# Routed expert results: an accumulating scatter into four sums replaced by a plain scatter to one row per token and rank, read back and added at the end

## The chip, the cores and the metric

The kernel runs on one core of a Trainium2 chip. The metric is the device time of one execution in microseconds (us), the median of three runs. The profile pages show one further execution with the hardware profiler on. Engines are named as in the profile: PE (matrix multiplies), PEld (its weight loads), DVE (VectorE), ACT (ScalarE), POOL (GpSimd), SP (SyncE, which issues most DMAs; its queue shows as SPq).

## The reference

A pre-norm decoder of two layers on x of 4 x 512 tokens x 256, in float32: six sublayers, each `x = x + f(layernorm(x), ...)`. The sixth, a mixture of experts, is what the change touches:

```python
masked = where(group_is_chosen, sigmoid(h @ gate_w.T) + gate_bias, 0)   # 32 experts, 4 of 8 groups
tki = top_k(masked, 8)[1]                                              # 8 experts a token
tkw = 2.5 * scores[tki] / scores[tki].sum(-1)
combine = (one_hot(tki, 32) * tkw[..., None]).sum(1)
g = silu(einsum('th,eih->tei', h, w_gate)); u = einsum('th,eih->tei', h, w_up)
routed = einsum('tei,ehi->th', g * u * combine[:, :, None], w_down)
x = x + routed + shared_expert(h)
```

So 2048 tokens go to 8 of 32 experts each: 16384 weighted rows of 256 values, eight of which are added to each token's row of x.

## The kernel before

The four batches of 512 tokens pass one after the other through six stages, in a loop of rounds: A (self-attention with a learned bias), B (cross-attention), C (a head-switching attention), D and E (self- and cross-attention of layer two) and F (the gate of the experts and the two shared experts). Each engine has its own program, and a barrier of all engines closes each stage. Behind the fourth round comes stage G, the routed experts of all 2048 tokens at once.

**Stage F** gates a batch. DVE finds the chosen experts (`f_rp`, L1327), counts tokens for each expert and writes into `xn` for each token a row of `ROW` = 290 values (1160 bytes): the normed x, the token's number, 32 weights and a pad. It also computes eight destinations a token (`slot`, L1351). Meanwhile POOL has one small power (L413) to do. PE fills the wait with multiplies of no use (L428). After F's barrier POOL issues 32 indirect DMAs (`to_slots`, L1360: 4 tiles of 128 tokens x 8 ranks), each of which scatters 128 rows into `slot_rows`, a table in DRAM in which every expert's tokens stand together. They run beside the next round's stage A, and those of the last round beside the start of G. SP stores x itself to the DRAM buffer `sums[0]` (L2198). In the last round SP also zeroes `sums[1..3]` after C and writes padding rows into `slot_rows` after E (L1409, L1412), and it loads the experts' weights into `g_W`: 25 during F, 7 more at G's start (L1400).

**Stage G** works on `NBLOCK` = 159 blocks of 128 rows, each of one expert. DVE first makes a table of which block is where (L1541 to L1568). Then for each block SP reads its place from the table and loads it (L1428, ring of 9); PE turns it (L1459), multiplies it by gate and up weights (L1467), turns the hidden values (L1476) and multiplies by the down weights (L1482); ACT copies and applies the sigmoid part; DVE multiplies (L1577), copies each row's token number (L1583) and writes the weighted result to a ring of `RY` = 24 blocks in `wbuf` (L1584, signal `y_up`). POOL (`g_pool`, L1447) sends each block with an indirect DMA that adds its rows to the tokens' rows in one of `NACC` = 4 buffers `sums`, after the add four blocks earlier into the same buffer has landed. At the end SP waits for all adds, reads the four sums back (16 loads of 512 KB, L1433), DVE adds them (three adds a batch, L1588 to L1590), and SP stores the output (L1436).

The order of the work is written out by hand: each engine runs its instructions in program order and waits on semaphores.

Of the kernel before, what the change touches and what calls it, by code (L numbers as in the profile page):

```python
# [229 lines left out]
def decoder(nc, io, out, rounds=B):  # L230
    ctx = ExitStack()
    with ctx:
# [38 lines left out]
        moeC = sb("moeC", [P, 3 * NE + 18 + NI])  # L271
# [916 lines left out]
        slot_rows = nc.dram_tensor("slot_rows", (NE * ROOM + P, ROW), F32, kind="Internal").ap()  # L1188
        sums = [nc.dram_tensor(f"sums{r}", (ROOM, DM), F32, kind="Internal").ap() for r in range(NACC)]
        padded, zeroed, experts_in = setup_loaded, setup_act, setup_dve  # L1190

        def f_mem(sb2):
# [103 lines left out]
        def f_dve(dve, ch, n, st):  # L1296
# [8 lines left out]
            key, weight = f2("key"), xn[:, :, DM + 1:DM + 1 + NE]  # L1305
            nc.vector.tensor_scalar(xn[:, :, DM], xn[:, :, DM], S * 1.0, None, ALU.add)
# [56 lines left out]
        RX, RT, RH, RY = 9, 3, 3, 24  # L1363
# [16 lines left out]
        MG["sum"] = MG["W"][:, :, :].rearrange("p e c -> p (e c)")[:, 0:NACC * NT * DM].rearrange("p (r t c) -> p r t c", r=NACC, t=NT)  # L1380
        MG["y"] = wbuf[:, :, :].rearrange("p a c -> p (a c)")[:, 0:RY * DM].rearrange("p (r c) -> p r c", r=RY)
        token = ctxT[:, 0, 0:RY].bitcast(U32)
# [3 lines left out]
                       *(f"added{r}" for r in range(NACC)), *(f"sums_in{q}" for q in range(B)), "summed", "stored")  # L1386
# [27 lines left out]
        def g_sp(sp):  # L1414
# [14 lines left out]
            for r in range(NACC):  # L1429
                sp.wait_ge(g(f"added{r}"), 16 * len(range(r, NBLOCK, NACC)))  # L1430
# [983 lines left out]
```

## Time and profile before

| | |
|---|---|
| median of 3 runs | 3895.63 us (3887.63 to 3898.33) |
| the profiled execution | 3894.2 us, of which the span 3892.5 us |
| mean clock granted to PE over the span | 0.961 of full speed |
| PE busy | 3448.8 us (89%) |
| DVE busy | 2415.2 us (62%) |
| ACT busy | 1803.4 us (46%) |
| POOL busy | 509.7 us (13%) |
| rounds (stages A to F, four times) | to about 3510 us |
| stage G | about 3510 to 3892 us |

The span runs from the first to the last instruction of the profiled execution; the 1.7 us around it are launch and end. Busy shares are averages over stages with different limits, so the sections below read stage by stage. An idle time in brackets behind a row names what the engine waited for last.

### The profile page before, as it was taken

The numbers are of one execution on the slowest core, as the hardware profiler recorded it, in microseconds if no ns is written. First come the engines' busy times: TensorE is split into PE (matmuls) and PEld (weight loads), VectorE is DVE, ScalarE is ACT, GpSimd is POOL, SyncE is SP. The second block draws the span as 40 slices with busy tenths as digits, with TensorE's granted clock in tenths as the row PEclk, the third lists the DMA queues.
The fourth block names the chain that finished last, engine by engine and source line by source line (L and its number), as shares of the span: only waits on it lengthen the run. The fifth ranks groups of instructions, "written<-read, shape, count | busy, mean of one in ns | idle before, by whom it ended". The sixth has DMA issues, their size and how long they took to land.

```text
span 3892.5 us, 62887 instructions
## 1 busy us (share of the span) xinstructions
PE 3448.8 (89%) x21953; PEld 1670.0 (43%) x21953; DVE 2415.2 (62%) x6385; ACT 1803.4 (46%) x3597; POOL 509.7 (13%) x451
## 2 busy tenths in 40 slices
PE   4999989997999989997999989997999889997992
PEld 2353445343353445343352445343352445344882
DVE  5568566854568576754568576853668576853553
ACT  1755544451755534451755434442755434442441
POOL 0000020003000020003000020003000020006885
PEclk9999999998999999998999999998999999997996
DMA  5413001314313001314313001214313201846997
GB/s 179 136 45 69 20 2 48 49 39 147 126 46 68 20 3 47 49 57 145 120 36 68 20 5 49 46 57 150 115 39 64 90 8 48 233 160 172 161 162 170
DMA packets 184288, 317.59 MB, mean 82 GB/s; under 512 B 29972, under 2 KB 139412, under 8 KB 178580
## 3 DMA queue, kind: packets, MB, share of 16 engines
q1 hardware_dynamic: 154920, 273.50, 25.2%
q0 software_dynamic: 29040, 39.86, 5.8%
q8 instruction: 187, 3.06, 0.3%
q14 instruction: 141, 1.16, 0.1%
HBM read 176.94 MB, written 116.70 MB: 75 GB/s over the span
## 4 chain that ended last, share of the span: by engine, by line
PE 67%; DVE 19%; ACT 4%; another core or an unknown queue 3%; issue 3%; SPq 1%; DMA 1%; PEldq 1%; POOL 0%; POOLq 0%; PEld 0%; DVEq 0%; ACTq 0%
PE ps L605 7%; PE ps L588 6%; PE ps L428 5%; DVE mx L771 5%; PE ps L532 4%; PE ps L1861 4%; PE ps L1467 3%; PE ps L593 3%; PE ps L1799 3%; PE ps L484 2%; PE ps L1782 2%; DVE ps L768 2%; PE ps L1482 2%; PE ps L1867 2%
## 5 line engine op out<-in xcount | busy, mean ns | idle before, releaser
L709 ACT ACTIVATE PT<-ps 128x512 f32<-128x512 f32 (+2 forms) x1280 | 643.8, 564 | 328.5 <-PE ps L593 174.7
L771 DVE TENSOR_REDUCE mx<-ps 128x1 f32<-128x512 f32 (+3 forms) x768 | 430.6, 617 | 79.4 <-PE ps L532 42.5
L588 PE MATMUL ps<-QS,KS 99*128 99x512 bf16 (+2 forms) x1280 | 419.6, 368 | 9.2 <-ACT PT L709 8.7
L532 PE MATMUL ps<-KS,QS 96*128 96x512 bf16 (+3 forms) x1280 | 392.2, 368 | 17.6 <-DVE mx L771 6.9
L768 DVE CUSTOM_DVE_ANT_0 ps<-ps,mneg 128x512 f32<-128x512 f32 x512 | 340.6, 717 | 82.3 <-PE ps L532 79.1
L406 POOL TENSOR_TENSOR rstd<-mv,half 128x4 f32<-128x4 f32 x20 | 20.3, 1015 | 2800.4 <-DVE mv L373 2800.4
L605 PE MATMUL ps<-PT,VP 128*32 128x512 f32 (+3 forms) x2560 | 373.7, 575 | 0.0
L428 PE MATMUL ps<-mneg,identb 128*128 128x512 bf16 x1240 | 327.8, 393 | 29.3 <-DVE a_fin L1976 10.9
L588 PEld LDWEIGHTS ps<-QS,KS 99*128 99x128 bf16 x1280 | 108.6, 97 | 393.3 <-ACT PT L709 236.4
L1447 POOL DMA_INDIRECT sums<-wbuf,ctxT x159 | 247.7, 1558 | 57.7 <-issue 36.0
L1976 DVE TENSOR_TENSOR a_fin<-a_fin,ps 128x512 f32<-128x512 f32 (+1 forms) x176 | 104.5, 635 | 208.6 <-PE ps L1841 207.3
L532 PEld LDWEIGHTS ps<-KS,QS 96*128 96x128 bf16 x1280 | 127.5, 100 | 223.0 <-DVE mx L771 73.0
L698 ACT ACTIVATE QS<-ps 3x512 bf16<-3x512 f32 x192 | 113.1, 589 | 225.6 <-PE ps L570 222.6
L1941 ACT ACTIVATE a_X<-ps,b1A 128x1024 f32<-128x1024 f32 (+2 forms) x152 | 169.2, 1156 | 72.1 <-PE ps L1805 71.5
L593 PE MATMUL ps<-mnegT,identb 128*128 128x512 bf16 x512 | 194.6, 380 | 0.0
L428 PEld LDWEIGHTS ps<-mneg,identb 128*128 128x128 bf16 x1240 | 118.5, 101 | 165.7 <-issue 29.8
L1917 ACT ACTIVATE a_fin<-ps 128x2048 f32<-128x2048 f32 (+1 forms) x64 | 79.2, 1237 | 216.4 <-remote 115.9
L1467 PE MATMUL ps<-g_W,g_xT 128*128 x636 | 167.6, 387 | 8.0 <-issue 8.0
L791 DVE RECIPROCAL rq<-ps 128x16 f32<-128x16 f32 x48 | 12.3, 257 | 224.8 <-PE ps L542 224.8
L1758 PE MATMUL ps<-wbuf,a_Y 128*128 128x512 f32 x256 | 137.7, 684 | 14.8 <-issue 13.3
L1929 ACT ACTIVATE a_fin<-a_fin,a_nm 128x512 f32<-128x512 f32 (+3 forms) x256 | 140.6, 550 | 2.2 <-DVE a_nm L1986 1.6
L1360 POOL DMA_INDIRECT slot_rows<-xn,slot x128 | 124.7, 974 | 79.8 <-remote 42.0
(332 smaller groups left out, 6024.4 us busy)
## 6 DMA issues: line engine op xcount, KB each, us to landing
slot_rows<-in_padrows SPq DMA_DIRECT2D x32, 725.0 KB, 19.7
scores<-a_fin SPq DMA_DIRECT2D x64, 256.0 KB
a_fin<-scores SPq DMA_DIRECT2D x32, 512.0 KB, 4.5
KS<-KP SPq DMA_DIRECT2D x240, 64.0 KB, 2.6
g_xb<-slot_rows SPq DMA_DIRECT2D x105, 145.0 KB
a_Y<-in_wA SPq DMA_DIRECT2D x4, 3072.0 KB, 13.3
scores<-a_fin SPq DMA_DIRECT2D x64, 192.0 KB, 2.9
a_fin<-scores SPq DMA_DIRECT2D x12, 1024.0 KB, 7.8
```

The lines of the kernel that those rows point to most:

```text
L428: nc.tensor.matmul(ps[:, bank, :], identb[:, :], mneg[:, 0, 0:BANK], start=True, stop=True)
L532: last = nc.tensor.matmul(o, m["QS"][0:KR, h, i * P:(i + 1) * P], m["KS"][0:KR, h, f:f + w], start=True, stop=not c.causal)
L588: last = nc.tensor.matmul(o, m["KS"][0:KST, h, j * P:(j + 1) * P], m["QS"][0:KST, h, q0:S], start=True, stop=plain)
L593: last = nc.tensor.matmul(o, identb[:, :], mnegT[:, j, :], start=False, stop=True)
L605: last = nc.tensor.matmul(ps[r:r + 32, 6, q0:S], m["VP"][:, j, h, :], m["PT"][:, mp % 2, j % 2, e, 0:S - q0], start=(j == 0), stop=(j == c ...
L709: nc.scalar.activation(m["PT"][:, mp % 2, j % 2, e, 0:w], ps[:, SLOTS + n % TURNED, 0:w], ACT.Exp, scale=HD ** -0.5).then_inc(g("exp"), 1)
L768: nc.vector.tensor_tensor_reduce(ps[:, k % SLOTS, 0:w], ps[:, k % SLOTS, 0:w], mneg[:, i, f:f + w], 1.0, NEG, ALU.add, ALU.max, m["mx"][:, ...
L771: nc.vector.tensor_reduce(m["mx"][:, h % 2, i, f // BANK:f // BANK + 1], ps[:, k % SLOTS, 0:w], AX.X, ALU.max, negate=True).then_inc(g("sl ...
L1447: nc.gpsimd.indirect_dma_start(out=sums[b % NACC], out_offset=bass.IndirectOffsetOnAxis(ap=token[:, b % RY:b % RY + 1], axis=0), in_=MG["y ...
L1467: last = nc.tensor.matmul(ps[:, 2 + b % 2, 0:2 * P], m["xT"][:, b % RT, k, :], m["W"][:, bass.ds(e, 1), 2 * P * k:2 * P * (k + 1)].rearran ...
L1861: last = nc.tensor.matmul(o, m["V"][:, j, h * AW:(h + 1) * AW], rhs, start=(j == 0), stop=(j == i), tile_position=(0, r))
L1941: nc.scalar.activation(m["hid"][k % 2][:, n * x:n * x + n, 0:w], ps[:, A_UP + n * x:A_UP + n * x + n, 0:w], ACT.Gelu, bias=b1A[:, 0:1]).th ...
```

## The change

The sums and their zeroing go. A DRAM table `parts` has one row of 256 values for each token and rank (16384 rows) and rows for padding; the result of a block's row goes to row 8 x token + rank with a plain indirect DMA, so no scatter waits for another. To know the row, F counts on POOL, for each token, which of its chosen experts comes first, second and so on (`f_pool`: a copy, five shifted adds, a subtraction and an add, each of 128 x 4 x 32 values) and writes 32 row numbers into `xn`. `ROW` grows from 290 to 320 values (1160 to 1280 bytes). Padding rows need destinations of their own, so the spare padding behind the table grows from 128 to 31 x 128 rows. x with the shared result goes to `x_kept_rows`, and SP loads it back (`kept`, 2 MB) at G's start, ahead of the first blocks. The ring of results shrinks from 24 to 8 blocks. At the end SP waits for all scatters, reads `parts` back in four loads of 4 MB into three buffers, and DVE adds eight rows and x for each token (eight adds a batch).

```diff
-ROW = DM + 1 + NE + 1
-NACC = 4
+ROW = DM + 2 * NE
...
+        def f_pool(pool, ch, n, st):
+            m = MF
+            to = [m["upto"][:, r, :, :] for r in range(2)]
+            half_e = NE // 2
+            nc.gpsimd.memset(m["upto"][:, :, :, 0:half_e], 0.0)
+            ch.link(nc.gpsimd.tensor_tensor(first_part[:, :], first_part[:, :], moeC[:, NE + 18 + NI:NE + 18 + 2 * NI], ALU.add))
+            next_pool(pool)
+            pool.wait_ge(sm["F", "chosen"], 1)
+            now, step = m["rp"][:, :, :], 1
+            ch.link(nc.gpsimd.tensor_copy(to[0][:, :, half_e:], m["rp"][:, :, :]))
+            for r, step in enumerate((1, 2, 4, 8, 16)):
+                a, b = to[r % 2], to[(r + 1) % 2]
+                ch.link(nc.gpsimd.tensor_tensor(b[:, :, half_e:], a[:, :, half_e:], a[:, :, half_e - step:half_e + NE - step], ALU.add))
+            ch.link(nc.gpsimd.tensor_tensor(b[:, :, half_e:], b[:, :, half_e:], m["rp"][:, :, :], ALU.subtract))
+            nc.gpsimd.tensor_tensor(xn[:, :, DM + NE:DM + 2 * NE], b[:, :, half_e:], spread(first_part[:, :], 2, [P, NI, NE]), ALU.add)
...
-        RX, RT, RH, RY = 9, 3, 3, 24
+        RX, RT, RH, RY, RB = 9, 3, 3, 8, 3
...
-            sp.dma_start(slot_rows[NE * ROOM:NE * ROOM + P, :], io["padrows"][0:P, :]).then_inc(padded, 16)
+            sp.dma_start(slot_rows[NE * ROOM:NE * ROOM + NSPARE * P, :], io["padtail"]).then_inc(padded, 16)
...
             sp.wait_ge(x_stored, 16)
+            sp.dma_start(m["kept"], x_kept_rows.rearrange("(t p) d -> p t d", p=P)).then_inc(g("kept_in"), 16)
             sp.wait_ge(g("tables"), 1)
...
-            for r in range(NACC):
-                sp.wait_ge(g(f"added{r}"), 16 * len(range(r, NBLOCK, NACC)))
+            for r in range(RY):
+                sp.wait_ge(g(f"part_out{r}"), 16 * len(range(r, NBLOCK, RY)))
+
+            def parts_back(q):
+                if q >= RB:
+                    sp.wait_ge(g("summed"), q - RB + 1)
+                sp.dma_start(m["back"][:, q % RB, :, :], parts[S * TOPK * q:S * TOPK * (q + 1), :].rearrange("(t p k) d -> p t (k d)", p=P, k=TOPK)).then_inc(g(f"parts_in{q}"), 16)
+
+            for q in range(RB):
+                parts_back(q)
             for q in range(B):
-                for r in range(NACC):
-                    sp.dma_start(m["sum"][:, r, NI * q:NI * (q + 1), :], sums[r][S * q:S * (q + 1), :].rearrange("(t p) d -> p t d", p=P)).then_inc(g(f"sums_in{q}"), 16)
-            for q in range(B):
+                if q + RB < B:
+                    parts_back(q + RB)
                 sp.wait_ge(g("summed"), q + 1)
-                sp.dma_start(out[q].rearrange("(t p) d -> p t d", p=P), m["sum"][:, 0, NI * q:NI * (q + 1), :]).then_inc(g("stored"), 16)
+                sp.dma_start(out[q].rearrange("(t p) d -> p t d", p=P), m["kept"][:, NI * q:NI * (q + 1), :]).then_inc(g("stored"), 16)
...
         def g_pool(pool):
-            pool.wait_ge(x_stored, 16)
-            pool.wait_ge(zeroed, 16 * NACC)
             for b in range(NBLOCK):
                 pool.wait_ge(g("y_up"), b + 1)
-                if b >= NACC:
-                    pool.wait_ge(g(f"added{b % NACC}"), 16 * (b // NACC))
-                nc.gpsimd.indirect_dma_start(out=sums[b % NACC], out_offset=bass.IndirectOffsetOnAxis(ap=token[:, b % RY:b % RY + 1], axis=0),
-                                             in_=MG["y"][:, b % RY, :], in_offset=None, compute_op=ALU.add).then_inc(g(f"added{b % NACC}"), 16)
+                nc.gpsimd.indirect_dma_start(out=parts, out_offset=bass.IndirectOffsetOnAxis(ap=part_row[:, b % RY:b % RY + 1], axis=0),
+                                             in_=MG["y"][:, b % RY, :], in_offset=None).then_inc(g(f"part_out{b % RY}"), 16)
...
                     if b >= RY:
-                        dve.wait_ge(g(f"added{b % NACC}"), 16 * (b // NACC - RY // NACC + 1))
+                        dve.wait_ge(g(f"part_out{b % RY}"), 16 * (b // RY))
                     dve.wait_ge(g("y_mm"), b + 1)
-                    nc.vector.tensor_copy(token[:, b % RY:b % RY + 1], x_block(b)[:, DM:DM + 1])
+                    nc.vector.tensor_copy(part_row[:, b % RY:b % RY + 1], x_block(b)[:, bass.ds(e + (DM + NE), 1)])
...
-                nc.vector.tensor_tensor(m["sum"][:, 2, tiles, :], m["sum"][:, 2, tiles, :], m["sum"][:, 3, tiles, :], ALU.add)
-                ch.link(nc.vector.tensor_tensor(m["sum"][:, 0, tiles, :], m["sum"][:, 0, tiles, :], m["sum"][:, 1, tiles, :], ALU.add))
-                nc.vector.tensor_tensor(m["sum"][:, 0, tiles, :], m["sum"][:, 0, tiles, :], m["sum"][:, 2, tiles, :], ALU.add).then_inc(g("summed"), 1)
+                for k in range(TOPK // 2):
+                    last = nc.vector.tensor_tensor(back[:, k, :, :], back[:, k, :, :], back[:, k + 4, :, :], ALU.add)
+                ch.link(last)
+                for k in range(2):
+                    last = nc.vector.tensor_tensor(back[:, k, :, :], back[:, k, :, :], back[:, k + 2, :, :], ALU.add)
+                ch.link(last)
+                ch.link(nc.vector.tensor_tensor(back[:, 0, :, :], back[:, 0, :, :], back[:, 1, :, :], ALU.add))
+                nc.vector.tensor_tensor(rows, rows, back[:, 0, :, :], ALU.add).then_inc(g("summed"), 1)
...
-                    if last and s == "C":
-                        zero_sums(sp)
```

POOL's program, from the end of a round's stage F to the block loop of G, stood so before (each row is a source line, an operation, the tile that it writes and those that it reads; x32 means that many in a row):

```order
L406 TENSOR_TENSOR rstd<-mv,half 128x4
L413 TENSOR_TENSOR rstd<-mv,half 128x4
L1360 DMA slot_rows<-xn,slot 69760x290 x32
L2214 REGISTER_ALU
L2214 COMPARE_AND_BRANCH
L1447 DMA sums<-wbuf,ctxT 2176x256 x159
```

and stands so now:

```order
L407 TENSOR_TENSOR rstd<-mv,half 128x4
L1359 MEMSET f_upto 128x8x16
L1360 TENSOR_TENSOR first_part<-first_part,moeC 128x4
L414 TENSOR_TENSOR rstd<-mv,half 128x4
L1364 COPY f_upto<-f_rp 128x4x32
L1367 TENSOR_TENSOR f_upto<-f_upto 128x4x32 x5
L1368 TENSOR_TENSOR f_upto<-f_upto,f_rp 128x4x32
L1369 TENSOR_TENSOR xn<-f_upto,first_part 128x4x32
L1378 DMA slot_rows<-xn,slot 73600x320 x32
L2236 REGISTER_ALU
L2236 COMPARE_AND_BRANCH
L1465 DMA parts<-wbuf,ctxT 24448x256 x159
```

Two instructions more stand ahead of the power in F and eight behind it, all in front of the barrier; the two runs of DMAs keep their places.

## Rows read from the trace of the kernel before

**Rows 1.** The page: span, two costliest groups (busy us, mean ns | idle before).

```profile
span 3892.5 us, 62887 instructions
...
L1447 POOL DMA_INDIRECT sums<-wbuf,ctxT x159 | 247.7, 1558 | 57.7 <-issue 36.0
...
L1360 POOL DMA_INDIRECT slot_rows<-xn,slot x128 | 124.7, 974 | 79.8 <-remote 42.0
```

**Rows 2.** Windows: the block loop (columns in the first line).

```profile
core 0: us, PE busy (x) PEld busy (x) DVE busy (x) ACT busy (x) POOL busy (x), PEclk, DMA share, GB/s
3600.00:3800.00 200.00, 199.92 (x1085) 161.18 (x1084) 108.14 (x362) 100.01 (x362) 167.39 (x108) 1.00 0.96 161
```

**Rows 3.** Timeline, end of G: start us, us, engine and line [idle before <-releaser].

```profile
3807.40 1.03 PE L1467 MATMUL ps<-g_W,g_xT 128*128 x4
3809.04 1.03 PE L1467 MATMUL ps<-g_W,g_xT 128*128 x4
...
3821.32 0.48 DVE L1584 TENSOR_SCALAR wbuf<-ps,g_xb 128x256 f32<-128x256 f32 x1
...
3854.86 1.56 POOL L1447 DMA_INDIRECT sums<-wbuf,ctxT  x1 [0.30 <-issue]
3858.74 19.46 SPq L1433 DMA_DIRECT2D g_W<-sums  x16
3867.36 1.22 DVE L1588 TENSOR_TENSOR g_W<-g_W 128x1024 f32<-128x1024 f32 x1 [45.56 <-DMA g_W<-sums]
...
3873.38 1.23 DVE L1588 TENSOR_TENSOR g_W<-g_W 128x1024 f32<-128x1024 f32 x1 [2.40 <-DMA g_W<-sums]
...
3887.88 1.23 DVE L1590 TENSOR_TENSOR g_W<-g_W 128x1024 f32<-128x1024 f32 x1
```

**Rows 4.** Windows: two stretches of weight loads in round 1, stage F.

```profile
868.00:880.00 12.00, 12.00 (x53) 6.76 (x52) 8.76 (x17) 3.24 (x5) 0.00 (x0) 1.00 1.01 381
872.00:874.00 2.00, 2.00 (x17) 1.80 (x17) 0.00 (x0) 0.27 (x1) 0.00 (x0) 1.00 1.01 424
```

**Rows 5.** Groups on POOL by form: adds of 512 and 256 values a partition.

```profile
L1075 POOL TENSOR_TENSOR c_tmp<-c_at,c_msk 128x512 f32<-128x512 f32 x40 | 42.3, 1058 | 273.3 <-DVE c_at L1122 270.8
...
L1078 POOL TENSOR_TENSOR c_ae<-c_ae,c_tmp 128x256 f32<-128x256 f32 x20 | 16.4, 820 | 1.6
...
L1079 POOL TENSOR_TENSOR c_ae<-c_tmp 128x256 f32<-128x256 f32 x20 | 14.5, 726 | 1.6
```

**Rows 6.** Timeline, end of the last stage F and start of G.

```profile
3499.25 1.01 POOL L413 TENSOR_TENSOR rstd<-mv,half 128x4 f32<-128x4 f32 x1 [20.70 <-DVE mv L373]
...
3505.49 0.18 DVE L1351 TENSOR_SCALAR slot<-f_p 128x32 uint32<-128x32 f32 x1
...
3510.54 0.40 SPq L2198 DMA_DIRECT2D sums<-x  x1
...
3550.04 0.96 POOL L1360 DMA_INDIRECT slot_rows<-xn,slot  x1 [0.30 <-issue]
...
3556.59 1.21 PE L1482 MATMUL ps<-g_W,g_hT 128*128 x2 [3.21 <-ACT g_hT L1520]
```

**Rows 7.** Windows: last round's stage E, under the padding writes and behind them.

```profile
3360.00:3424.00 64.00, 64.00 (x371) 23.61 (x364) 51.43 (x170) 39.14 (x72) 0.00 (x0) 1.00 0.97 323
...
3424.00:3470.00 46.00, 45.68 (x253) 17.51 (x252) 16.29 (x49) 27.54 (x51) 0.00 (x0) 1.00 0.00 1
```

**Rows 8.** Windows: stage A's first matmuls to the first L1799, rounds 1, 2 and 4.

```profile
56.40:126.70 70.30, 69.97 (x366) 29.63 (x366) 30.54 (x49) 27.10 (x26) 0.00 (x0) 1.00 0.57 176
903.90:995.30 91.40, 76.56 (x367) 32.01 (x367) 30.67 (x49) 25.85 (x25) 27.74 (x29) 0.88 0.60 185
...
2644.40:2736.20 91.80, 76.51 (x368) 32.04 (x368) 30.61 (x49) 25.85 (x25) 28.46 (x29) 0.86 0.58 184
```

**Rows 9.** SP's register moves at L1428, G's start and block loop (ns min/median/max).

```profile
L1428 SPq MOVE g_xb<-slot_rows x2: 701/705/709, 3536.7 to 3544.4; - x2
...
L1428 SPq MOVE x<-slot_rows x39: 9/29/378, 3606.6 to 3789.4; - x39
```

More of the change, by code:

```diff
@@ L1185, in decoder @@
         w_in = [sem(f"w_in{e}_F") for e in range(NSH)]
-        slot_rows = nc.dram_tensor("slot_rows", (NE * ROOM + P, ROW), F32, kind="Internal").ap()
-        sums = [nc.dram_tensor(f"sums{r}", (ROOM, DM), F32, kind="Internal").ap() for r in range(NACC)]
-        padded, zeroed, experts_in = setup_loaded, setup_act, setup_dve
+        slot_rows = nc.dram_tensor("slot_rows", (NE * ROOM + NSPARE * P, ROW), F32, kind="Internal").ap()
+        parts = nc.dram_tensor("parts", (TOKENS * TOPK + (NE + NSPARE) * P, DM), F32, kind="Internal").ap()
+        x_kept_rows = nc.dram_tensor("x_kept_rows", (TOKENS, DM), F32, kind="Internal").ap()
+        padded, experts_in = setup_loaded, setup_dve
         def f_mem(sb2):
@@ L1303, in product @@
                 nc.vector.tensor_tensor(m["gu"][:, e, :], m["si"][:, e, :], ps[:, 2 + e, :], ALU.mult).then_inc(g("gu"), 1)
-            key, weight = f2("key"), xn[:, :, DM + 1:DM + 1 + NE]
-            nc.vector.tensor_scalar(xn[:, :, DM], xn[:, :, DM], S * 1.0, None, ALU.add)
+            key, weight = f2("key"), xn[:, :, DM:DM + NE]
             dve.wait_ge(g("lg_exp"), 1)
@@ L1379, in decoder @@
         MG = scope(g_mem)
-        MG["sum"] = MG["W"][:, :, :].rearrange("p e c -> p (e c)")[:, 0:NACC * NT * DM].rearrange("p (r t c) -> p r t c", r=NACC, t=NT)
+        MG["back"] = MG["W"][:, :, :].rearrange("p e c -> p (e c)").rearrange("p (r t c) -> p r t c", r=RB, t=NI)
         MG["y"] = wbuf[:, :, :].rearrange("p a c -> p (a c)")[:, 0:RY * DM].rearrange("p (r c) -> p r c", r=RY)
-        token = ctxT[:, 0, 0:RY].bitcast(U32)
+        MG["kept"] = wbuf[:, :, :].rearrange("p a c -> p (a c)")[:, RY * DM:(RY + NT) * DM].rearrange("p (t c) -> p t c", t=NT)
+        part_row = ctxT[:, 0, 0:RY].bitcast(U32)
         scratch = ctxT[:, 1, :]
@@ L1385, in decoder @@
         moe_signals = ("tables", "late_in", *(f"x_in{r}" for r in range(RX)), "xt_mm", "xt_up", "gu_mm", "silu", "hid", "ht_mm", "ht_up", "y_mm", "y_up",
-                       *(f"added{r}" for r in range(NACC)), *(f"sums_in{q}" for q in range(B)), "summed", "stored")
+                       *(f"part_out{r}" for r in range(RY)), "kept_in", *(f"parts_in{q}" for q in range(B)), "summed", "stored")
         sm.update({("G", signal): s for signal, s in zip(moe_signals, [s for (stage, _), s in list(sm.items()) if stage in "CE"])})
@@ L1547, in g_dve @@
             ch.link(nc.vector.tensor_reduce(size[:, NE:2 * NE], full, AX.X, ALU.add))
-            nc.vector.tensor_copy(start[:, 0:NE], moeC[:, NE + 18 + NI:2 * NE + 18 + NI])
-            nc.vector.tensor_tensor(start[:, NE:2 * NE], moeC[:, NE + 18 + NI:2 * NE + 18 + NI], size[:, 0:NE], ALU.add)
+            nc.vector.tensor_copy(start[:, 0:NE], moeC[:, NE + 18 + 2 * NI:2 * NE + 18 + 2 * NI])
+            nc.vector.tensor_tensor(start[:, NE:2 * NE], moeC[:, NE + 18 + 2 * NI:2 * NE + 18 + 2 * NI], size[:, 0:NE], ALU.add)
             ch.link(nc.vector.tensor_tensor(size[:, NE:2 * NE], size[:, NE:2 * NE], size[:, 0:NE], ALU.subtract))
@@ L2068, in more_dve @@
             nc.vector.memset(onesb[:, :], 1.0)
[L2069 to L2070 removed]
+            nc.vector.tensor_copy(first_part[:, :], moeC[:, NE + 18:NE + 18 + NI])
             nc.vector.tensor_copy(earlierb[:, :], m["tri"][:, :])
```

41 lines of the change are left out of this document (21 added, 20 removed).

## The prediction

> **What bounds the kernel now.** I read the page first, for what a scatter costs: POOL's accumulating scatter holds it 1558 ns in each of 159 blocks, the plain scatter into `slot_rows` only 974 ns in each of 128 [rows 1]. Then the windows, for what binds the block loop: PE is busy 199.92 of 200 us and POOL 167.39 [rows 2]. So the loop runs at PE's pace, and the timeline gives that pace: 1.64 us from one gate-and-up group to the next [rows 3]. POOL needs 1.56 + 0.30 = 1.86 us for each block [rows 3], falls behind by 0.22 a block, and the ring of 24 results lets it be late without stopping PE. The bill comes behind the loop. The last weighted result is ready at 3821.32 + 0.48 = 3821.8, the last add is issued at 3854.86 and over at 3856.4, SP sees it landed at 3858.74, and the read-back, the adds and the store fill the rest to 3892.5 [rows 3]. This **tail of 70.7 us** is what the change rewrites; in the loop itself it can win nothing, for PE has no idle time there to give.
>
> The second view is a comparison of the same work in different rounds. From the first matmul of stage A to its first L1799, round 1 takes 70.3 us, round 2 91.4 and round 4 91.8, round 3 about the same; the matmuls are the same 366 to 368, PE busy goes only from 70.0 to 76.6, and the one thing beside it that differs is 27.7 us of POOL's plain scatters [rows 8]. The same shows at G's start: until the last slot scatter at 3550.04 a register move on SP takes 0.7 us, against a median of 29 ns in the block loop, and PE's first result comes only at 3556.59 [rows 6, 9]. So something in the back-to-back plain scatters of rows of 1160 bytes, one per 0.97 + 0.30 = 1.27 us, slows all engines' instruction streams by about 21 us a round; the accumulating scatters at 1.86 us do not, with PE full [rows 2]. The trace does not say which property does it (pace, row length, kind of scatter). Two rivals rest on this.
>
> **The change part by part.**
>
> *The tail.* In the loop a plain scatter costs POOL 0.30 + 0.97 = 1.27 us [rows 1, 3], less than PE's 1.64, so POOL keeps up, and the last scatter is over 1.3 us behind the last result (before: 34.6). Landing: 3858.74 - 3856.42 = 2.3 us, kept [rows 3]. Then the read-back. Before, the first batch's 2.1 MB came in 8.6 us and the next 6.0 later (3858.74, 3867.36, 3873.38), so 2.6 us fixed and 349 GB/s [rows 3]. Now 2048 x 8 x 1024 bytes = 16.8 MB come, twice as much, in stretches of 8 KB for a token instead of 1 KB. The nearest row for long stretches is 381 GB/s in a weight load [rows 4]: 44.0 us. The ends are 349 GB/s (48.1) and the best two microseconds of that load, 424 GB/s (39.6) [rows 3, 4]. The adds of batches 1 to 3 lie under the loads: 8 x 1.22 = 9.8 us [rows 3] against 11 for a load. The fourth load waits for a buffer until batch 1 is summed, some 24 us in, while loads 2 and 3 run until 36; free. The last batch's 9.8 us stand alone, and the store from 3889.1 to 3892.5 keeps its 3.4 [rows 3]. Sum: 1.3 + 2.3 + 2.6 + 44.0 + 9.8 + 3.4 = 63.4, against 70.7: **-7.3** (-11.7 to -3.2). So 33 us of POOL's lag are removed, and nearly all is given back as 8.4 MB more to read and five more adds.
>
> *The loop:* 0. Its scatters move no more bytes than the adds did and need no wait. The ring of 8 gives each result 13 us until its slot is wanted; a plain scatter needs 1.3 to issue and about 2.3 to land. DVE's extra register step hides: it is busy 108 of 200 us [rows 2].
>
> *Stage F, four times.* POOL's chain of eight operations starts when L413 ends, at 3500.26 [rows 6]. For 128 values I extend the 1058 ns at 512 and 726 at 256 by their slope to 0.56 us [rows 5]: 8 x 0.56 and gaps, some 5 us, ending near 3505.3. DVE's own last step, the slots, ends at 3505.67, and the barrier opens only before 3510.54, when SP stores x [rows 6]. So 0; if the cover is thinner, up to 2 us a round, 8 in all. The memset and the first add sit ahead of POOL's wait and cost nothing.
>
> The Trainium skill speaks against this placing ("SBUF — State Buffer", "Who interferes with whom"): VectorE's instructions with two inputs in SBUF and GpSimd's reads exclude each other, and the later one waits. The trace may bear it out, as like adds on POOL average 820 and 726 ns [rows 5]. By that rule DVE's slots would come up to 8 x 0.56 = 4.5 us later; an estimate with half of that covered is 2 us a round, and the sum would be 3897.
>
> *Padding and zeroing.* 31 x 128 rows of 1280 bytes instead of 128 of 1160 are 4.9 MB more, the 32 wider pads 2.5 MB more: at 323 GB/s 23 us more of DMA behind 3424, in a stretch of 46 us whose DMA share is 0.00 [rows 7]. PE was busy 64 of 64 us while the padding ran [rows 7]. So 0, and the zeroing that goes was as well covered: 0.
>
> *G's start.* SP's queue carries 2.1 MB of `kept` ahead of the first blocks, while slot scatters run: at the read-back's net 255 GB/s (2.1 MB in 8.2 us) up to +8.2. But until 3553 all engines crawl anyway [rows 6, 9], which hides most: +2 (0 to 8.2).
>
> *Slot scatters and block loads:* 10% more bytes each. POOL's time is set by 128 rows, not their bytes, as long as the kinds are alike: 0, with the rivals below for what may be wrong in this.
>
> **Sum:** the profiled execution's 3894.2, 1.4 below the median shown, - 7.3 + 2 = **3889**. With all ends of the terms together the forecast's own range is 3882 to 3907. About 0.3% (12 us, so 3884 to 3907) is what a measurement of this kernel can tell from no change: the forecast lies within.
>
> **Rivals.**
>
> *Faster: the slowdown was the rows' length.* Rows of 1280 bytes stand at multiples of 256 bytes, rows of 1160 do not. If the odd rows made the scatters disturb the other engines, rounds 2 to 4 fall back to round 1's 70.3: 3 x 21.2 = 64 [rows 8], and at G's start PE could work 8 blocks ahead of POOL (the ring), 8 x 1.64 = 13. Then 3889 - 77 = 3812. For it: the accumulating scatters have aligned rows of 1024 bytes and disturb nothing. Against: they are also slower paced. The Trainium skill has a rule to this side ("DMA: Bandwidth & Descriptors", "How a descriptor splits into AXI transactions"): a descriptor that does not start at a multiple of 256 bytes fetches bytes for nothing. No row here shows rows of both kinds in one sort of scatter.
>
> *Slower: the plain scatter itself is the cause.* Then it enters the block loop, which had none. The place is L1465, one per 1.64 us, between 1.27 (disturbs) and 1.86 (does not) [rows 1, 3]. It limits itself: a slowed PE feeds POOL more slowly, and at 1.86 it is known harmless, so at most 159 x 0.22 = 35 us are lost: 3924; at half, 3906. It decides from a pace of about 1.8 down. Against: DMA share and bytes in the loop stay what they are.
>
> *Slower: the wider slot rows lengthen the disturbance.* If it goes by bytes, 10% of 40 us, 4 us in each of four places: 3889 + 16 = 3905.
>
> The change could also not do what it says if POOL did not follow PE, that is if a plain scatter of results took over 1.64 us; the 128 slot scatters speak against that [rows 1], and it would fall under the second rival.
>
> **How the numbers follow.** The forecast has 0.42 (0.08 below 3884, 0.30 within, 0.04 above); it needs nothing that the trace does not show. The first rival gets 0.30: aligned against odd rows is the one difference between the two scatters that the change itself removes. The second gets 0.18 (0.16 slower by over 0.3%, 0.02 within), since pace explains the trace equally well but its price shrinks by itself; the third 0.10, half on each side of 3907. Faster 0.08 + 0.30 = 0.38; within 0.30 + 0.02 + 0.05 = 0.37; slower 0.04 + 0.16 + 0.05 = 0.25. The likeliest single case is 3889. The range has to reach the first rival, 3812 less the gain of a better read-back, so 3807, and most of the second: 3918.
>
> **What would show it.** Right: POOL's scatter at L1465 near 0.97 us with no run of POOL behind PE's end; some 63 us from the last L1602 to the span's end; loads of 4 MB about 11 us apart, then eight adds; PE's period 1.64. The windows of stage A decide the first rival: 91 or 70 us. The second would show as a period over 1.64 with idle PE in the loop, and the third as a window over 95. Wrong in the terms: a read-back under 349 GB/s, adds that are not hidden under the loads, a stage F whose barrier waits for POOL, or a first result in G later than 3560.

## The result and the profile after

The changed kernel takes 3900.42 us (median of 37 runs) against 3894.84 for the kernel before (37 runs): ratio 1.0014, 95% interval 1.0009 to 1.002. It is slower by 5.6 us, where 7 less than the median was forecast. The page of its profiled execution (3901.2 us) has these lines in place of [rows 1]:

```profile
span 3898.2 us, 62953 instructions
...
L1485 PE MATMUL ps<-g_W,g_xT 128*128 x636 | 168.2, 388 | 0.1
L1465 POOL DMA_INDIRECT parts<-wbuf,ctxT x159 | 152.3, 958 | 138.2 <-DVE wbuf L1602 117.4
```

POOL's scatter is down from 1558 to 958 ns, and POOL now waits for DVE (117.4 us) instead of running behind it. So the part of the change that was meant to work does. The timeline of the end, in place of [rows 3] (start us, us, engine, line):

```profile
3838.92 0.48 DVE L1602 TENSOR_SCALAR wbuf<-ps,g_xb 128x256 f32<-128x256 f32 x1
...
3840.20 0.96 POOL L1465 DMA_INDIRECT parts<-wbuf,ctxT  x1 [0.30 <-issue]
3842.76 22.29 SPq L1450 DMA_DIRECT2D g_W<-parts  x4
3855.12 4.63 DVE L1609 TENSOR_TENSOR g_W<-g_W 128x1024 f32<-128x1024 f32 x4 [15.71 <-DMA g_W<-parts]
...
3864.83 4.63 DVE L1609 TENSOR_TENSOR g_W<-g_W 128x1024 f32<-128x1024 f32 x4 [0.17 <-DMA g_W<-parts]
...
3874.62 4.63 DVE L1609 TENSOR_TENSOR g_W<-g_W 128x1024 f32<-128x1024 f32 x4 [0.24 <-DMA g_W<-parts]
...
3885.35 4.63 DVE L1609 TENSOR_TENSOR g_W<-g_W 128x1024 f32<-128x1024 f32 x4 [1.19 <-DMA g_W<-parts]
...
3893.66 1.23 DVE L1615 TENSOR_TENSOR wbuf<-wbuf,g_W 128x1024 f32<-128x1024 f32 x1
```

From the last weighted result (3839.4) to the end are 58.8 us, 11.9 less than the 70.7 before. But the last result comes at 3839.4 instead of 3821.8. The windows say where: the block loop, in place of [rows 2].

```profile
core 0: us, PE busy (x) PEld busy (x) DVE busy (x) ACT busy (x) POOL busy (x), PEclk, DMA share, GB/s
3600.00:3800.00 200.00, 192.01 (x998) 149.50 (x997) 96.97 (x333) 91.29 (x333) 106.14 (x111) 0.99 0.59 166
```

In the same 200 us PE does 998 matmuls instead of 1085, at a granted clock of 0.99 against 1.00; DVE and ACT do 8% less as well. PE, which was busy all the time, now stands idle for 8 of the 200 us. I cut each run of this study at four marks of its trace, and this table is read throughout. "G lead" runs from the first slot scatter behind the last stage F to the end of the first weighted result, "loop" from there to the end of the last one, "tail" to the end of the span:

| run | last slot scatters begin | G lead | loop | tail | span |
|---|---|---|---|---|---|
| before | 3510.7 | 47.7 | 263.3 | 70.7 | 3892.5 |
| the change | 3510.4 | 47.8 | 281.1 | 58.8 | 3898.2 |
| plain scatter in the kernel before | 3510.7 | 49.7 | 272.4 | 36.9 | 3869.7 |
| fixed rows | 3517.2 | 48.0 | 275.9 | 58.4 | 3899.5 |
| ring of 24 | 3522.6 | 50.1 | 281.3 | 63.3 | 3917.4 |
| shifted scatter | 3517.0 | 48.2 | 265.0 | 58.5 | 3888.6 |
| shifted, paced in all rounds | 3459.3 | 27.3 | 351.3 | 58.6 | 3896.6 |
| shifted, halves | 3517.0 | 48.2 | 264.9 | 55.1 | 3885.2 |
| shifted, halves, paced in rounds 1 to 3 | 3450.6 | 47.6 | 265.4 | 55.0 | 3818.6 |
| the same by landing | 3456.2 | 48.0 | 266.5 | 55.4 | 3826.2 |
| before, paced in rounds 1 to 3 | 3459.7 | 47.8 | 263.4 | 70.4 | 3841.2 |

So the change takes 11.9 us off the tail and puts 17.8 on the loop; the rounds ahead of G end as they did (3510.4 and 3510.7). (The first column moves by up to 12 us between executions of kernels whose rounds are the same; the other columns hardly do, so I compare those.)

What got slower in the loop is not an operation. PE and DVE read each block's expert number, and SP its place, from a small table into a register. Here are these register loads of DVE (first) and PE in the loop, before and after (duration ns min/median/max, from the view of one source line):

```profile
L1579 DVEq TENSOR_LOAD <-table x120: 300/315/707, 3601.3 to 3798.9; - x120
...
L1486 PEldq TENSOR_LOAD <-table x120: 299/311/729, 3601.3 to 3799.0; - x120
```

```profile
L1597 DVEq TENSOR_LOAD <-table x112: 304/506/718, 3599.7 to 3800.0; - x112
...
L1504 PEldq TENSOR_LOAD <-table x111: 299/348/699, 3599.7 to 3798.3; - x111
```

DVE's median rises from 315 to 506 ns. PE's load sits between two groups of matmuls (gate and up, L1485, and down, L1500), so a longer one can delay the group behind it. The idle time before the down group adds up to 9.0 us over the loop against 0.5 before:

```profile
L1482 PE MATMUL ps<-g_W,g_hT 128*128 x314 | 98.3, 395 | 0.5 <-ACT g_hT L1520 0.5
...
L1500 PE MATMUL ps<-g_W,g_hT 128*128 x315 | 102.6, 408 | 9.0 <-ACT g_hT L1538 8.6
```

This idle time is not the delay of the register loads. 7.7 us of it are seven single stalls of 0.9 to 1.9 us, most of them some 23 us apart (most of the rest are short gaps at the loop's end). Each ends 0.14 us behind ACT's copy L1538, when the last load of PE has been over for 1.4 to 2.8 us. In six of the seven ACT had begun its copy L1533 only 1.1 to 1.4 us behind the PE result that it reads, where it usually takes 0.14. Here is one of them (timeline):

```profile
3699.57 0.38 PE L1477 MATMUL ps<-ident,g_xb 128*128 128x128 f32 x2
...
3701.28 0.38 ACT L1533 ACTIVATE g_xT<-ps 128x256 f32<-128x256 f32 x1 [1.68 <-PE ps L1477]
3701.55 0.27 ACT L1538 ACTIVATE g_hT<-ps 128x128 f32<-128x128 f32 x1
...
3701.97 0.69 PE L1500 MATMUL ps<-g_W,g_hT 128*128 x2 [1.04 <-ACT g_hT L1538]
```

So the loop lost time in two ways: through a few pauses of ACT, and through register loads that lengthen single blocks without such a stall. The table counts both, from the times between PE's gate-and-up groups; "over" is the time of these blocks above 1.64 us each. Some records are missing from the traces, so the sums meet the loop's times only within a few us.

| run | loop | stalls of PE over 0.3 us | over | other blocks with a PE load of 0.4 us or more | over |
|---|---|---|---|---|---|
| before | 263.3 | 0 | 0 | 31 | 3.0 |
| the change | 281.1 | 7 | 10.0 | 61 | 9.9 |
| plain scatter in the kernel before | 272.4 | 7 | 10.5 | 38 | 2.7 |
| fixed rows | 275.9 | 8 | 11.0 | 49 | 4.3 |
| ring of 24 | 281.3 | 9 | 13.5 | 56 | 8.9 |
| shifted scatter | 265.0 | 4 | 5.0 | 3 | 0.2 |

Sorting DVE's loads by how long after the start of POOL's latest scatter they start gives the pattern (counts of 133 loads of the loop, from 3596 us on, worked out from their starts in the trace; the counts beside them are those of 135 in the kernel before; the 10 and 11 that start later are left out):

| start after POOL's | after: loads | median us | end after POOL's start | before: loads | median us |
|---|---|---|---|---|---|
| 0.0 to 0.2 us | 17 | 0.549 | 0.67 | 13 | 0.350 |
| 0.2 to 0.4 | 4 | 0.312 | 0.63 | 13 | 0.473 |
| 0.4 to 1.4 | 17 | 0.31 to 0.36 | as they come | 65 | 0.31 to 0.37 |
| 1.4 to 1.6 | 65 | 0.585 | 2.12 | 14 | 0.308 |
| 1.6 to 1.8 | 20 | 0.371 | 2.11 | 19 | 0.314 |

The long loads that start 1.4 to 1.8 us behind a scatter's start mostly end at the same moment: of DVE's 72 over 0.42 us in the whole loop, the middle half end 2.10 to 2.12 us behind it. Something holds them until then. The long ones just behind a scatter's start are the same case, counted from the scatter before: of 14, the middle half end 2.11 to 2.12 us behind that one's start, but anywhere from 0.66 to 0.74 behind the latest. So one bad place is enough to account for both, and it goes with the end of a scatter: 2.12 us behind the start is 1.16 behind the end of a scatter of 0.96 us, and in the kernel before, with scatters of 1.56 us, the middle half of the 19 long loads end 1.04 to 1.20 us behind an end as well. There, POOL's own period of 1.86 us slid past PE's 1.64, so the loads stood at every distance and only one in five was caught. In the change POOL fires 0.3 us behind DVE's result, the loads follow that result by a fixed time as well, and most of them (102 of 133) start where loads are caught.

### The profile page after: what moved, and what is told of

It is laid out like the page before. It is cut to its first block, busy times and chain, and to the rows that moved or that the text cites. A ratio compares the mean times of both kernels' runs of the same rounds, so it can differ in the third digit from the quotient of the medians.

```text
span 3898.2 us, 62953 instructions
## 1 busy us (share of the span) xinstructions
PE 3454.0 (89%) x21953; PEld 1668.9 (43%) x21953; DVE 2438.4 (63%) x6400; ACT 1802.7 (46%) x3597; POOL 429.4 (11%) x491
## 3 DMA queue, kind: packets, MB, share of 16 engines
q14 instruction: 141, 1.16, 0.1%
## 4 chain that ended last, share of the span: by engine, by line
PE 68%; DVE 20%; ACT 4%; issue 4%; another core or an unknown queue 2%; DMA 1%; PEldq 1%; SPq 0%; DVEq 0%; PEld 0%; POOL 0%; POOLq 0%; ACTq 0%
PE ps L606 7%; PE ps L589 6%; PE ps L429 5%; DVE mx L772 5%; PE ps L533 4%; PE ps L1886 4%; PE ps L1485 3%; PE ps L594 3%; PE ps L1824 3%; PE ps L485 2%; PE ps L1500 2%; PE ps L1807 2%; DVE ps L769 2%; PE ps L1783 2%
## 5 line engine op out<-in xcount | busy, mean ns | idle before, releaser
L769 DVE CUSTOM_DVE_ANT_0 ps<-ps,mneg 128x512 f32<-128x512 f32 x512 | 340.7, 717 | 82.3 <-PE ps L533 79.1
L533 PEld LDWEIGHTS ps<-KS,QS 96*128 96x128 bf16 x1280 | 127.7, 100 | 224.1 <-DVE mx L772 73.9
L1485 PE MATMUL ps<-g_W,g_xT 128*128 x636 | 168.2, 388 | 0.1
L1465 POOL DMA_INDIRECT parts<-wbuf,ctxT x159 | 152.3, 958 | 138.2 <-DVE wbuf L1602 117.4
L1807 PE MATMUL ps<-a_X 32*128 32x128 f32 (+3 forms) x1024 | 91.4, 473 | 47.6 <-ACT a_fin L1942 43.8
```

The lines of the kernel that those rows point to most:

```text
L533: last = nc.tensor.matmul(o, m["QS"][0:KR, h, i * P:(i + 1) * P], m["KS"][0:KR, h, f:f + w], start=True, stop=not c.causal)
L769: nc.vector.tensor_tensor_reduce(ps[:, k % SLOTS, 0:w], ps[:, k % SLOTS, 0:w], mneg[:, i, f:f + w], 1.0, NEG, ALU.add, ALU.max, m["mx"][:, ...
L1485: last = nc.tensor.matmul(ps[:, 2 + b % 2, 0:2 * P], m["xT"][:, b % RT, k, :], m["W"][:, bass.ds(e, 1), 2 * P * k:2 * P * (k + 1)].rearran ...
L1807: last = nc.tensor.matmul(ps[:, hh, 0:(i + 1) * P], m["qk"][r:r + 32, 4 * hq + hf, i * P:(i + 1) * P], m["qk"][r:r + 32, 4 * hq + 2 + hf, ...
```

## The experiments

Three theories for the 17.8 us: **1**, the plain scatter at a fixed moment of the block lengthens the register loads; **2**, DVE's copy from a column that a register names; **3**, the ring of 8 results, DVE waiting for a landing.

**Plain scatter in the kernel before**

```diff
-                                             in_=MG["y"][:, b % RY, :], in_offset=None, compute_op=ALU.add).then_inc(g(f"added{b % NACC}"), 16)
+                                             in_=MG["y"][:, b % RY, :], in_offset=None).then_inc(g(f"added{b % NACC}"), 16)
```

> The kernel before with its accumulating scatter turned into a plain one and nothing else: ring of 24, waits on the scatter four blocks earlier, a fixed column for the token number, rows of 1160 bytes. It leaves out the addition of the rows, so its output is not the sum. In the changed kernel the block loop (first to last weighted result) takes 281 us against 263 before. Theory 1 (the plain scatter, fired at a fixed moment of each block by DVE's result, lengthens the register loads of the other engines): the loop grows here too, to 275 to 285 us, with DVE's register loads at L1579 near 0.5 us median instead of 0.315. Theory 2 (DVE's copy from a column that a register names) and theory 3 (the ring of 8): the loop stays at 263. In all of them POOL's lag of 33 us goes, so the time is near 3876 by theory 1 and near 3861 by the others.

3871.43 us (a single run); loop 272.4, tail 36.9.

```profile
L1579 DVEq TENSOR_LOAD <-table x115: 301/372/636, 3599.8 to 3799.9; - x115
```

The plain scatter alone brings 9.1 us into the loop, with the ring of 24 and the fixed column in place. The loop is 3 us below theory 1's bounds and 9 above the others'; DVE's loads at 0.372 are longer, not at the 0.5 expected. So the plain scatter close behind DVE's result has at least half of it. The register loads, which theory 1 names as the way, carry little of it here: in this run the seven stalls of PE are 10.5 us over, and the blocks with a long load only 2.7, no more than before. The tail shows what POOL's lag was worth by itself: 70.7 - 36.9 = 33.8.

**Fixed rows**

```diff
-                    nc.vector.tensor_copy(part_row[:, b % RY:b % RY + 1], x_block(b)[:, bass.ds(e + (DM + NE), 1)])
+                    nc.vector.tensor_scalar(part_row[:, b % RY:b % RY + 1], moeC[:, NE + 16:NE + 17], 1.0 * P * b, None, ALU.add)
```

> The changed kernel, but DVE computes each destination from the block's number and the partition by an instruction without a register, in place of the copy from a register-named column. It leaves out the sorting of results by token, so its output is not the reference's. Theory 2 (that copy): the loop falls from 281 to about 264 us and the time to about 3884. Theories 1 and 3: the loop stays at 277 to 283.

3901.72 us (a single run); loop 275.9, that is 5.2 below the change and 12.6 above before. Neither bound was met: 5.2 of the 17.8 went, so the copy can have a part, but the smaller one; eight stalls with 11.0 us stayed. Its register step also moves DVE's result, and with it the scatter, against the loads; and the rows written here are contiguous. The run does not separate these.

**Ring of 24**

```diff
-        RX, RT, RH, RY, RB = 9, 3, 3, 8, 3
+        RX, RT, RH, RY, RB, RS = 9, 3, 3, 24, 3, 8
...
-                        dve.wait_ge(g(f"part_out{b % RY}"), 16 * (b // RY))
+                        dve.wait_ge(g(f"part_out{b % RS}"), 16 * (b // RS - RY // RS + 1))
...
                 pool.wait_ge(g("y_up"), b + 1)
+                if b >= RS:
+                    pool.wait_ge(g(f"part_out{b % RS}"), 16 * (b // RS))
```

> The changed kernel with a ring of 24 results instead of 8 (the signal that one is free counts by eights, and POOL waits for the scatter eight blocks earlier); x is loaded back behind the loop instead of at G's start, behind the first of the four read-backs. Theory 3 (ring of 8, DVE waits for a landing): the loop falls to about 264 us. Theories 1 and 2: it stays at 277 to 283. The later load of x (2.1 MB) costs up to 5 us at the end in every case.

3919.46 us (a single run); loop 281.3. Theory 3 falls. The tail is 4.5 us longer by the late load of x, as expected; most of the rest of the difference stands in the rounds ahead (12 us in the first column).

**Shifted scatter**

```diff
                 pool.wait_ge(g("y_up"), b + 1)
+                pool.wait_ge(g("xt_mm"), min(b + 6, NBLOCK))
```

> The changed kernel with one more wait on POOL: block b is scattered only when PE has also turned block b + 5, some 0.65 us after DVE's result, so that a scatter starts when the register loads of that block are over. Theory 1: register loads fall back to 0.31 us, the loop to 263 to 267 us, the time to about 3884 (ratio to the kernel before about 0.997). Theories 2 and 3: loop 281, time 3900.

```profile
L1598 DVEq TENSOR_LOAD <-table x119: 301/311/533, 3600.1 to 3799.0; - x119
...
L1505 PEldq TENSOR_LOAD <-table x119: 298/307/475, 3600.2 to 3799.0; - x119
```

The plain scatter, its rows, the copy and the ring are all still there, the work only gains a wait, which puts the scatter 1.28 us behind DVE's result instead of 0.28 (medians; 0.65 expected), and the loop falls by 16.1 us to 265.0. 143 of DVE's 158 loads now start 0.4 to 0.6 us behind a scatter's start, which is 2.0 to 2.2 behind the start of the one before, and take 0.311. So it is shown that the moment of the plain scatter costs the 16 us, and not the plain scatter as such. That the register loads are the way, as theory 1 has it, is shown for a part only: the long loads are gone (3 blocks are left), the stalls are down from 7 to 4, and what the scatter does to ACT in these no view shows.

The time is 3890.94 us, ratio 0.9987 (0.9972 to 1.0001), not the 3884 expected. That is 9.5 us below the change's 3900.42, where the loop alone gives 16.1: in the profiled execution the rounds ahead took 6.6 us longer. Why they did is not shown.

**Shifted, paced in all rounds.** The prediction's other open point was stage A's 21 us in rounds 2 to 4. In the change, with rows of 1280 bytes, they are still there (windows of the profile after, rounds 1 to 4, from the first matmul to the first L1824, as [rows 8]):

```profile
55.70:125.90 70.20, 69.87 (x370) 29.55 (x371) 30.54 (x49) 27.08 (x26) 0.00 (x0) 1.00 0.56 179
903.20:991.60 88.40, 74.80 (x370) 31.40 (x370) 30.60 (x49) 25.85 (x25) 28.80 (x29) 0.89 0.61 195
1773.30:1864.40 91.10, 73.94 (x366) 31.06 (x366) 30.61 (x49) 25.85 (x25) 28.38 (x29) 0.88 0.59 192
2644.20:2735.50 91.30, 74.79 (x372) 31.70 (x373) 30.62 (x49) 25.85 (x25) 28.12 (x29) 0.90 0.58 190
```

So the row length is not the cause (the first rival falls). Most of the some 20 us is time in which PE stands idle (88.4 - 74.8, 91.1 - 73.9); some 3 us are its matmuls at a lower granted clock (0.88 to 0.90 over these windows; 74.8 us busy against 71.4 at 0.96 in the run that follows). The clock follows the stall here: in the kernel before PE does nothing from 925 to 930, and the next 5 us are granted 0.50, the lower level of 1.2 GHz.

```profile
925.00:930.00 5.00, 0.00 (x0) 0.00 (x0) 0.40 (x1) 1.49 (x1) 3.78 (x5) 0.98 0.35 119
930.00:935.00 5.00, 4.56 (x18) 2.05 (x19) 0.00 (x0) 0.39 (x1) 3.78 (x5) 0.50 0.76 214
```

The next edit asks about the pace:

```diff
                     nc.gpsimd.indirect_dma_start(out=slot_rows, out_offset=bass.IndirectOffsetOnAxis(ap=slot8[:, i, k:k + 1], axis=0),
                                                  in_=xn[:, i, :], in_offset=None).then_inc(scattered, 16)
+                    nc.gpsimd.memset(idle[:, :], 0.0)
+                    pool.drain()
```

> The kernel with the shifted block scatter (the run before), and in addition POOL fills a tile of 512 values a partition behind each of the 32 slot scatters of a round, so that these come about every 1.8 us instead of every 1.27. Question: why the same work of stage A takes 91 us in rounds 2 to 4 and 70 in round 1. Theory A (each scatter holds the other engines up for its own fixed time, so the number counts): the windows of stage A stay near 91 us, and the time is that of the shifted kernel plus up to 8 us, since POOL comes to the blocks some 17 us later. Theory B (the pace counts: with pauses the other engines' instruction streams keep up): the windows fall to 70 to 78 us, rounds 2 to 4 are shorter by 13 to 21 us each, and the time is 3840 to 3860.

3897.0 us, ratio 1.0003 (0.9994 to 1.0013): no difference, made of two large ones. The windows of its stage A, rounds 2 to 4, and POOL's timeline there:

```profile
909.20:981.00 71.80, 71.41 (x365) 30.11 (x366) 30.75 (x49) 25.86 (x25) 26.43 (x32) 0.96 0.65 203
1759.50:1831.20 71.70, 71.31 (x373) 30.11 (x375) 30.57 (x49) 25.86 (x25) 25.04 (x32) 0.96 0.65 205
2612.80:2684.60 71.80, 71.29 (x365) 30.18 (x366) 30.56 (x49) 25.91 (x26) 25.11 (x32) 0.96 0.64 206
```

```profile
922.91 1.40 POOL L1379 DMA_INDIRECT slot_rows<-xn,slot  x1 [1.78 <-issue]
924.31 0.54 POOL L1381 MEMSET idle<- 128x512 f32 x1
926.63 1.41 POOL L1379 DMA_INDIRECT slot_rows<-xn,slot  x1 [1.78 <-issue]
```

The stall is gone: 71.7 to 71.8 against 88 to 91, with the same bytes, rows and number of scatters. The scatters of rounds 1 to 3 came 3.3 us apart at the least and 4.5 on average (3.7 in the lines above) and not 1.8, since the drain took longer than I had allowed; the 32 took 138 us. In the last round that holds POOL until 3576 and PE stands still behind the ring: G lead 27.3, but a loop of 351.3. This wait (79.1 us on DVE's result, which waits for POOL) is the other difference:

```profile
L1504 PE MATMUL ps<-g_W,g_hT 128*128 x30 | 11.3, 466 | 84.6 <-DVE wbuf L1606 79.1 <-ACT g_hT L1542 4.3 <-issue 1.1
```

**A smaller fill**: the same with `idle` of 192 values instead of 512.

> The same with a tile of 192 values, a slot scatter about every 1.5 us. Theory A: windows of stage A near 91 us. Theory B: between those of the paced run and 91.

3893.64 us (a single run), windows of 71.4 to 71.6. Inconclusive as a dose: here, too, the drain set the pace (slot scatters over 138 to 144 us a round), so no pace between 1.27 us and these was tried.

**Halves**: read-back, adds and stores in eight pieces.

```diff
-        RX, RT, RH, RY, RB = 9, 3, 3, 8, 3
+        RX, RT, RH, RY, RB, NQ = 9, 3, 3, 8, 6, 8
...
-                sp.dma_start(m["back"][:, q % RB, :, :], parts[S * TOPK * q:S * TOPK * (q + 1), :].rearrange("(t p k) d -> p t (k d)", p=P, k=TOPK)).then_inc(g(f"parts_in{q}"), 16)
+                sp.dma_start(m["back"][:, q % RB, :, :], parts[TOKENS // NQ * TOPK * q:TOKENS // NQ * TOPK * (q + 1), :].rearrange("(t p k) d -> p t (k d)", p=P, k=TOPK)).then_inc(g(f"parts_in{q}"), 16)
```

> The shifted kernel with the read-back in eight loads of 2 MB and six buffers, and adds and stores by half batches. In the changed kernel the tail from the last weighted result is 58.8 us, in which DVE works 39 us nearly without a pause behind a first load of 12.4. If the tail is bound by DVE's adds: first adds 5 us earlier, the tail near 54. If it is bound by the transfer of 16.8 MB: only the last adds get shorter, by 5 us, and the tail is near 54 as well, but DVE waits for each load; if transfers of half the size are slower, no gain.

```profile
3833.51 13.28 SPq L1450 DMA_DIRECT2D g_W<-parts  x7
3841.12 2.50 DVE L1611 TENSOR_TENSOR g_W<-g_W 128x512 f32<-128x512 f32 x4 [10.97 <-DMA g_W<-parts]
...
3882.03 0.69 DVE L1617 TENSOR_TENSOR wbuf<-wbuf,g_W 128x512 f32<-128x512 f32 x1
```

3885.25 us, ratio 0.9973 (0.996 to 0.9987); tail 55.1, 3.4 shorter. The first adds start 7.6 us behind the issue instead of 12.4, and from there DVE works without a wait to 3882.7: 41.6 us for 64 adds, where the whole batches took 39.8 with their waits. So in this run the tail is bound by DVE's adds, not by the transfer (in the change itself DVE still waited 1.6 us between batches); smaller adds cost a little of the earlier start.

**Shifted, halves, paced in rounds 1 to 3**: the fill and drain of the smaller size, with POOL's last round written behind its loop and left unpaced.

```diff
+                    if paced:
+                        nc.gpsimd.memset(idle[:, :], 0.0)
+                        pool.drain()
...
-            with pool.Fori(0, rounds) as b:
+            def pool_round(paced):
...
+            with pool.Fori(0, rounds - 1) as b:
+                pool_round(True)
+            pool_round(False)
```

> The shifted kernel with the read-back in halves, and the slot scatters of rounds 1 to 3 spaced out by a short fill and a drain on POOL behind each; those of the last round follow each other as before, so that POOL comes to the blocks in time. In the paced run the windows of stage A fell to 71.8 us, but its last round's scatters ran for 113 us beside G and held the block loop up by 86. Expected from that: windows of 71 to 72 in all rounds, G's lead back at 48 us, loop 265, tail 55, and the time 58 below that of the run in halves, near 3827 (ratio to the kernel before 0.983). If the stall only moves elsewhere (to where POOL's scatters now end, in stages A and B), the rounds stay at 870 us and the time near 3885.

```profile
904.60:976.10 71.50, 71.17 (x369) 30.00 (x369) 30.56 (x49) 25.91 (x26) 21.29 (x32) 0.96 0.65 206
1754.60:1826.00 71.40, 71.02 (x366) 29.95 (x366) 30.71 (x49) 26.11 (x26) 21.98 (x32) 0.96 0.65 204
2604.30:2676.40 72.10, 71.33 (x370) 30.11 (x372) 30.56 (x49) 26.50 (x26) 21.11 (x34) 0.96 0.64 205
```

3827.61 us, ratio 0.9847 (0.9829 to 0.9865). All terms came as expected: windows of 71 to 72, G lead 47.6, loop 265.4, tail 55.0. It beats both kernels.

**The same by landing**

```diff
+                    if i * TOPK + k >= depth:
+                        pool.wait_ge(scattered, 16 * (n + i * TOPK + k - depth + 1))
```

> The same, but in place of the fill and the drain each slot scatter of rounds 1 to 3 waits until the one before it has landed (some 3.3 us apart instead of 4.3); POOL's rounds are written out instead of looped. If the pace is what counts: windows of 71 to 76 us, as in the run before. If it was POOL's drain that spared the others: windows near 91.

3827.92 us (a single run), window of round 2:

```profile
909.40:981.30 71.90, 71.56 (x366) 30.15 (x366) 30.56 (x49) 25.90 (x26) 19.62 (x19) 0.96 0.65 210
```

No drain and no fill, scatters 2.7 us apart at the least and 3.8 to 4.0 on average, and the stall is gone as well. So the drain is not what spares the other engines. Whether it is the time between scatters or that only one is in flight, these runs do not tell apart.

**Before, paced in rounds 1 to 3**: the same drain and fill in the kernel before.

> The kernel before, with its accumulating scatters, its rows of 1160 bytes and nothing else changed but the slot scatters of rounds 1 to 3 spaced out. If the stall of stage A belongs to the plain scatters' pace alone: three windows of 71 to 72 us instead of 91 and a time near 3836 (ratio 0.985). If the row length has a part in it: less.

3836.27 us, ratio 0.9861 (0.9843 to 0.988), windows of 71.7 to 72.6. With rows of 1160 bytes the stall goes just the same: it has nothing to do with the change, and the row length hardly a part in it.

## Why the prediction was wrong

The time lies inside the stated range and within 0.3% of before, but on the other side of it. Point by point:

- **The tail, -7.3:** the mechanism was right, the size off: -11.9, just past the term's own end of -11.7. The last scatter was over 1.8 us behind the last result (1.3 forecast), landed in 1.6 (2.3), and read-back with adds took 52.1 us (56.4). The transfer was better than I took it: from the issue to the last batch's first add are 42.6 us (2.6 + 44.0 forecast), 394 GB/s for 16.8 MB with the fixed part in it. The DMA view gives 403 GB/s for 3843 to 3886, some output stores among them. The adds of one batch take 9.5 us and a load about as long, so DVE hardly pauses; that they lie "under" the loads was a near thing, and in the run in halves they, not the transfer, are the bound.
- **The loop, 0:** this is the step that failed, a term put at 0 without a range, in the sentence "Its scatters move no more bytes than the adds did and need no wait." Bytes and waits were not what counted. It measured +17.8, and the shifted run takes 16.1 of that back with one wait: the cost is the moment at which the scatter falls, through lengthened register loads and short pauses of ACT at which PE stalls. The second rival had the place (L1465) and nearly the size (3906 at half; measured 3900), but not the mechanism: it took pace for the cause, and in the shifted run the pace is higher still (265.0 / 158 = 1.68 us a block against 1.78) with register loads at their normal length. What I missed in the profile of before was POOL's lag as a benefit: its scatters slid past the loads and never locked to them (one load in five was long, and PE never stalled).
- **Stage F, 0:** nearly right. POOL's chain, in place of [rows 6], with two groups of DVE:

```profile
3498.57 1.01 POOL L414 TENSOR_TENSOR rstd<-mv,half 128x4 f32<-128x4 f32 x1 [20.52 <-DVE mv L374]
...
3499.91 2.43 POOL L1367 TENSOR_TENSOR f_upto<-f_upto 128x128 f32<-128x128 f32 x5
...
3500.85 2.18 DVE L383 TENSOR_SCALAR f_xnA<-a_Y,mv,rstd 128x256 f32<-128x256 f32 x4
...
3502.95 0.40 POOL L1369 TENSOR_TENSOR xn<-f_upto,first_part 128x128 f32<-128x128 f32 x1
...
3505.81 0.18 DVE L1353 TENSOR_SCALAR slot<-f_p 128x32 uint32<-128x32 f32 x1
```

  It ends at 3503.35, 3.8 us after the power's end at 3499.58 (5 forecast), and SP stores x at 3510.24 (3510.54 before). But the power ended earlier too. Counted from its end, DVE's slots come after 6.41 us instead of 5.41, in all four rounds, and x is stored 0.3 to 0.7 us later a round, some 2 us in all and not 0. By the rule of the Trainium skill ("SBUF — State Buffer", "Who interferes with whom") DVE's steps would have been held up by some 2 us a round, by the prediction's estimate. The trace agrees in direction with half of it: DVE is slower while POOL's chain runs, L383 above all (579 to 614 ns each, 406 to 411 before). L383 reads one tile beside per-partition values, so whether this is the case of two inputs no run shows.
- **Padding, 0:** right. The window from 3424 to 3470 has a DMA share of 0.37 instead of 0.00 [rows 7], 17 us where I had said 23, and PE is busy 45.68 of 46 us as before.

```profile
3424.00:3470.00 46.00, 45.68 (x253) 17.96 (x253) 15.95 (x48) 26.90 (x50) 0.00 (x0) 1.00 0.37 127
```

- **G's start, +2:** 47.8 against 47.7, so 0.1. The load of x costs nothing there: in the two runs that do not load it ahead of the blocks (the plain scatter in the kernel before, the ring of 24) G lead is no shorter (49.7, 50.1). That the stall hides it is only argued.
- **The first rival:** the windows stay at 88 to 91, and the rule it was set beside ("DMA: Bandwidth & Descriptors", "How a descriptor splits into AXI transactions" in the Trainium skill) decides nothing here: rows at multiples of 256 bytes stall stage A as the others did, and both stop when they are spaced out. The stall that I noticed was real, worth 3 x 20 us. Of my list of its possible causes (pace, row length, kind) the row length is out, and spacing the scatters removes it, which bears out pace unless it is that only one is in flight; I gave the larger chance to the wrong one.
- **The third rival:** no window grew, so it falls too.

## What to carry to other kernels

Look where a profile shows the same work at two speeds before looking at the change: here 60 us lay in a stall beside the scatters, ten times what the change was about, and a few lines remove it. When an engine that ran late begins to follow another one closely, ask what it will now coincide with in every iteration, down to register loads; a wait that moves it by one microsecond can be worth more than the work saved. When a reading explains a loss, add up what it can explain: here the long register loads were the visible sign, and over half of the loss in the change, and all of it with the plain scatter alone, sat in a few stalls that they do not explain. And when a lag is removed by moving more data, price both ends: 33.8 us of lag were gained, and 21.9 of them went back for read-back and adds.

## What was unexpected of the hardware

A register load of 0.31 us takes up to 0.7 when it falls near the end of another engine's scatter: the ones that are caught end 1.16 us behind the end of a plain scatter of 0.96 us (2.12 behind its start), and in the kernel before 1.04 to 1.20 us behind the end of one of 1.56 us. With plain scatters 0.28 us behind DVE's results, PE stalled in the loop seven to nine times for 0.6 to 2.4 us, each time until just behind a copy of ACT; with the accumulating scatters of the kernel before it never did. Scatters of 128 rows every 1.27 us stretch 71 us of other engines' work to 88 to 92; 3.8 us apart on average (2.7 at the least) they leave it at 71 to 72, and that with a DMA share of 0.65 instead of 0.60. What inside the chip the loads, ACT's pauses and the scatter share stays open, as does whether the stall of stage A is the same effect: that they belong together is only argued. A drain on POOL behind a scatter makes it wait for more than the instruction itself: the next scatter starts 3.3 us after the one before at the least, where scatter, fill and gap would be 1.8.
